# Softplus as one ScalarE function for two rows at a time, and one pair of states read out by two engines

**Profiler page.** One profiled execution on the slowest core, in us unless ns is written; L12 is line 12 of the kernel. 1 busy time (PEld: TensorE's weight loads), 2 busy tenths in 40 slices (PEclk: granted clock), 3 DMA queues, 4 the chain that ended last, 5 costly groups with the idle time before them and its releaser, 6 DMA issues. The chain is left out here.

```text
span 638.9 us, 11327 instructions; the slowest of 8 cores (632.5 to 638.9 us)
## 1 busy us (share of the span) xinstructions
PE 542.6 (85%) x3092; PEld 439.0 (69%) x3092; DVE 547.5 (86%) x751; ACT 438.7 (69%) x970; POOL 477.5 (75%) x223
## 2 busy tenths in 40 slices
PE   2698699779999988999997667897696698999997
PEld 0477589668877677986876655655454487888986
DVE  5384967899999999999999999999995587897764
ACT  1158668988887999789789778687661523484744
POOL 0005995799999999999999999999996364343133
PEclk9799799799999998999998897899796798999999
DMA  7897800002410000530000159000191465132011
GB/s 219 277 247 189 267 1 2 2 1 101 163 38 16 2 17 4 156 108 18 1 18 1 68 178 284 18 1 18 32 291 40 118 170 166 55 100 75 30 37 67
DMA packets 25856, 57.45 MB, mean 90 GB/s; under 512 B 4065, under 2 KB 6529, under 8 KB 25794
## 3 DMA queue, kind: packets, MB, share of 16 engines
q1 hardware_dynamic: 25506, 56.55, 29.5%
q10 hardware_dynamic: 288, 0.18, 0.2%
HBM read 50.28 MB, written 6.44 MB: 89 GB/s over the span
## 5 line engine op out<-in xcount | busy, mean ns | idle before, releaser
L917 POOL TENSOR_TENSOR dbu<-du,bc 128x1024 f32<-128x1024 f32 x128 | 299.2, 2369 | 59.4 <-DVE du L832 59.4
L579 ACT ACTIVATE dA<-dt,c_small 128x256 f32<-128x256 f32 x512 | 213.4, 463 | 46.3 <-DVE hC L771 38.9
L857 DVE TENSOR_TENSOR_SCAN dA<-dA,dbu 128x512 f32<-128x512 f32 x152 | 178.0, 1211 | 4.1 <-POOL dbu L917 3.0
L857 DVE TENSOR_TENSOR_SCAN hS<-dA,dbu 128x512 f32<-128x512 f32 x104 | 121.6, 1204 | 10.8 <-ACT dA L579 8.0
L928 POOL TENSOR_TENSOR hS<-hS,bc 128x1024 f32<-128x1024 f32 x52 | 123.2, 2369 | 7.2 <-DVE hS L857 7.2
L400 PE MATMUL Y<-c_ident,hC 128*128 128x128 f32 x608 | 81.7, 286 | 17.6 <-DVE hC L771 17.6
L771 DVE TENSOR_TENSOR hC<-dA,bc 128x512 f32<-128x512 f32 x152 | 96.2, 673 | 0.3 <-PE Y L400 0.3
L400 PEld LDWEIGHTS Y<-c_ident,hC 128*128 128x128 f32 x608 | 72.8, 148 | 29.0 <-issue 27.5
L400 PE MATMUL Y<-c_ident,hS 128*128 128x128 f32 x416 | 60.0, 294 | 15.3 <-POOL hS L928 15.2
L473 PE MATMUL side<-sh_tile,sh_weights 128*128 128x256 f32 x256 | 63.5, 400 | 9.4 <-ACT dt L655 5.2
L400 PEld LDWEIGHTS Y<-c_ident,hS 128*128 128x128 f32 x416 | 52.5, 153 | 21.5 <-issue 21.0
(11 more groups left out here) (191 smaller groups left out, 808.4 us busy)
## 6 DMA issues: line engine op xcount, KB each, us to landing
bc<-b_scratch SPq DMA_DIRECT2D x31, 512.0 KB, 4.2
ada<-in_adaT SPq DMA_DIRECT2D x8, 512.0 KB, 11.4
sh_tile<-in_x SPq DMA_DIRECT2D x7, 512.0 KB, 7.5
sh_weights<-in_inT SPq DMA_DIRECT2D x6, 512.0 KB, 12.3
c_out_w<-in_outT SPq DMA_DIRECT2D x1, 2048.0 KB, 17.0
o_scratch<-oS SPq DMA_DIRECT2D x8, 256.0 KB, 2.0
c_conv_w<-in_filmW SPq DMA_DIRECT2D x1, 2048.0 KB, 12.5
sh_weights<-in_filmW SPq DMA_DIRECT2D x1, 2048.0 KB, 17.7
```

The costliest lines, as they stand in the source:

```text
L579: last = act.activation(dA[:, q % A_RING, e, :], dt[j % 2][:, e, :], ACT.Exp, scale=C["A"][:, 2 * j + e, n:n + 1])
L857: dve.tensor_tensor_scan(out.rearrange("p e t -> p (e t)"), dA[:, q % A_RING, :, :].rearrange("p e t -> p (e t)"), dbu[(q // 2) % B_RING][ ...
L917: gps.tensor_tensor(dbu[p % B_RING][:, :, :, :], du[j % 2][:, :, :].unsqueeze(1).broadcast_to([P, 2, 2, GT]), bc[:, 0, n:n + 2, :].unsquee ...
```

**Old kernel.**

| what | value |
|---|---|
| time, median of 3 runs | 642.05 us (641.36 to 660.08) |
| profiled execution | 640.46 us, span 638.9 us on core 4 |
| VectorE (DVE) busy | 547.5 us, 86% |
| GpSimd (POOL) busy | 477.5 us, 75% |
| ScalarE (ACT) busy | 438.7 us, 69% |
| TensorE (PE) busy | 542.6 us, 85% |
| table loads of ScalarE | 34, 1283 ns each, 43.6 us |

**Computes.**

```python
dt = jax.nn.softplus(einsum('bsr,dr->bsd', dt_r, dt_proj_w) + dt_proj_b)
A = -jnp.exp(A_log)
def step(h, inp):
    dA = jnp.exp(dt_t[:, :, None] * A)
    h = h * dA + (dt_t * u_t)[:, :, None] * B_t[:, None, :]
    y = jnp.einsum('bdn,bn->bd', h, C_t)
    return (h, y)
y = transpose(ys) + u * D_param
y = y * silu(z)
return einsum('bsd,ed->bse', y, out_proj_w)
```

**Modification.** Softplus becomes one ScalarE function, from the PSUM bank to a tile `step` in SBUF, for two rows one after the other (rows 2 and 3, then rows 0 and 1 of the next group). It has a table of its own, which is loaded before the two rows and changed back after them. The VectorE addition goes. `du` and the copy to `dt` read `step`, at places listed by unit; the PSUM bank is free when the softplus is done. In row 2 the sixth pair changes from G to H: VectorE scans and reads out its first state as in D, and GpSimd reads out the second as in G.

```diff
-KINDS = ["GDGDGDDD", "GDGDGDDD", "GDGDGGDD", "GDGDDDGD"]
+KINDS = ["GDGDGDDD", "GDGDGDDD", "GDGDGHDD", "GDGDDDGD"]
+def vector_states(j, p):
+    return (0,) if KINDS[j][p] == "H" else (0, 1)
+def gpsimd_states(j, p):
+    return slice(1, 2) if KINDS[j][p] == "H" else slice(0, 2)
...
     ("XI", 2, 1, [3, 5, 6, 8]),
-    ("DT", 1, 0, [8]),
     ("O", 0, -1, [9, 9, 9, 9, 10, 10, 10, 10]),
-    ("CV", 2, 1, [11, 11, 11, 14]),
+    ("DT", 2, 0, [11]),
+    ("DT", 3, 0, [11]),
+    ("CV", 2, 1, [12, 12, 12, 15]),
...
-    ("DT", 2, 0, [24]),
...
-    ("DT", 3, 0, [39]),
...
     ("DT", 0, 1, [49]),
+    ("DT", 1, 1, [49]),
...
-    ("DT", 1, 0): [3],
+    ("DT", 2, 0): [3],
+    ("DT", 3, 0): [3],
...
-STEP1, STEP2, DT_AFTER, DU_AFTER, COPY_AFTER = 1, 2, 4, 4, 7
+SOFT_AT = [(13, 0, (2, 3)), (50, 1, (0, 1))]
+SOFT_HEAD = [(4, 0, (2, 3)), (50, 1, (0, 1))]
+DU_AT = [(2, 0, 1), (17, 0, 2), (33, 0, 3), (53, 1, 0)]
+COPY_AT = [(2, 0, 1), (17, 0, 2), (33, 0, 3), (54, 1, 0)]
...
-            take_functions(LOG_EXP)
-            if step == 0:
...
-                act.activation(tmp[:, :], src[:, :], ACT.Abs).then_inc(soft_step, 1)
...
-                act.activation(tmp[:, :], tmp[:, :], ACT.Exp, scale=-1.0).then_inc(soft_step, 1)
...
-                act.activation(tmp[:, :], tmp[:, :], ACT.Ln, bias=1.0).then_inc(soft_step, 1)
+            take_functions(SOFTPLUS)
...
+            wait(act, filled["DT"], nth("DT", j, own))
+            wait(act, du_done, own * 4 + (j - 1))
+            wait(act, dtc_done, own * 4 + (j - 1))
+            act.activation(step[j % 2][:, :], bank[dt_bank(j, at, own)][:, :], ACT.Softplus).then_inc(soft_done, 1)
...
-            dve.scalar_tensor_tensor(src[:, :], src[:, :], 0.0, tmp[:, :], ALU.max, ALU.add).then_inc(dt_done, 1)
...
-            gps.tensor_tensor(h, h, bc[:, 1, n:n + 2, :].unsqueeze(2).broadcast_to([P, 2, 2, GT]), ALU.mult).then_inc(hcP_done, 1)
+            states = gpsimd_states(j, p)
+            h, count = hS[S_SLOT[i]][:, states, :, :], states.stop - states.start
+            gps.tensor_tensor(h, h, bc[:, 1, n + states.start:n + states.stop, :].unsqueeze(2).broadcast_to([P, count, 2, GT]), ALU.mult).then_inc(hcP_done, 1)
```

More of the change, by code:

```diff
@@ L57, in slot_free @@
     return next(k for k in range(i - 1, i - 1 - n, -1) if table[k % n] == table[i]) + 1
-KINDS = ["GDGDGDDD", "GDGDGDDD", "GDGDGGDD", "GDGDDDGD"]
-D_PAIRS = [[p for p, kind in enumerate(kinds) if kind == "D"] for kinds in KINDS]
-G_PAIRS = [[p for p, kind in enumerate(kinds) if kind == "G"] for kinds in KINDS]
+KINDS = ["GDGDGDDD", "GDGDGDDD", "GDGDGHDD", "GDGDDDGD"]
+D_PAIRS = [[p for p, kind in enumerate(kinds) if kind in "DH"] for kinds in KINDS]
+G_PAIRS = [[p for p, kind in enumerate(kinds) if kind in "GH"] for kinds in KINDS]
 D_BASE = [sum(len(D_PAIRS[i]) for i in range(j)) for j in range(5)]
@@ L152 @@
 PARTS = {"Z": 4, "O": 8, "XI": 4, "CV": 4, "XP": 4, "DT": 1, "XN": 1, "FM": 8, "FT": 1}
-A_AFTER = {"XN": 1, "XI": 2, "XP": 3, "O": 4, "DT": 1, "FM": 2, "FT": 1}
-STEP1, STEP2, DT_AFTER, DU_AFTER, COPY_AFTER = 1, 2, 4, 4, 7
+A_AFTER = {"XN": 1, "XI": 2, "XP": 3, "O": 4, "FM": 2, "FT": 1}
+SOFT_AT = [(13, 0, (2, 3)), (50, 1, (0, 1))]
+SOFT_HEAD = [(4, 0, (2, 3)), (50, 1, (0, 1))]
+DU_AT = [(2, 0, 1), (17, 0, 2), (33, 0, 3), (53, 1, 0)]
+COPY_AT = [(2, 0, 1), (17, 0, 2), (33, 0, 3), (54, 1, 0)]
 R_AFTER = 1
@@ L174 @@
 PAIRS = UNITS // 2
-LOG_EXP, SILU = "natural_log_exp_and_others", "silu_and_others"
+LOG_EXP, SILU, SOFTPLUS = "natural_log_exp_and_others", "silu_and_others", "softplus"
 FAR = 1e30
@@ L207, in mamba @@
     uD = sb("uD", [P, 2, GT])
-    tmp = sb("tmp", [P, D])
+    step = [sb(f"step{i}", [P, D]) for i in range(2)]
     zs = [sb(f"zs{i}", [P, GB, 2 * P]) for i in range(2)]
@@ L237, in mamba @@
     filled["FT"] = filled["FM"]
-    xin_done, u_done, xd_done, dt_done, zs_done, og_done = (
-        sem(n) for n in ("xin_done", "u_done", "xd_done", "dt_done", "zs_done", "og_done"))
+    xin_done, u_done, xd_done, soft_done, zs_done, og_done = (
+        sem(n) for n in ("xin_done", "u_done", "xd_done", "soft_done", "zs_done", "og_done"))
     b_first = sem("b_first")
     tap_done = sem("tap_done")
-    soft_step = sem("soft_step")
     du_done, dtc_done, uD_done, dmm_done, yz_done, yt_done, yzf_done = (
@@ L252, in mamba @@
     PER_GROUP = {"Z": 4, "XN": 2, "XI": 4, "CV": 4, "XP": 1, "DT": 4, "O": 2, "FM": 0, "FT": 0}
-    EMPTIED = {"Z": zs_done, "XN": xn_done, "XI": xin_done, "CV": u_done, "XP": xd_done, "DT": dtc_done, "O": og_done, "FM": film_v, "FT": film_v}
+    EMPTIED = {"Z": zs_done, "XN": xn_done, "XI": xin_done, "CV": u_done, "XP": xd_done, "DT": soft_done, "O": og_done, "FM": film_v, "FT": film_v}
     def nth(kind, j, g):
@@ L281, in mamba, with dt_bank @@
     side_base = {at: 2 + sum(len(side_at(i)) for i in range(FIRST, at)) for at in range(FIRST, NG + 1)}
+    def dt_bank(j, at, own):
+        c = [entry[:3] for entry in side_at(at)].index(("DT", j, own - at))
+        return (side_base[at] + c) % BANKS
     def earlier(back, c, at, g, listed):
@@ L298, in bank_freed @@
         j, p = old // NST, old % NST // 2
-        if KINDS[j][p] == "D":
+        if KINDS[j][p] == "D" or KINDS[j][p] == "H" and q % 2 == 0:
             wait(eng, hcD_done, (go * ND + (D_BASE[j] + D_PAIRS[j].index(p))) * 2 + q % 2 + 1)
@@ L394, in _, with accumulate @@
     def _(pe):
-        def accumulate(src):
-            for n in range(2):
+        def accumulate(src, states):
+            for n in states:
                 for k in range(2):
@@ L407, in vector_pair @@
             wait(pe, hcD_done, 2 * (g * ND + (i + 1)))
-            accumulate(hC[C_SLOT[i]]).then_inc(yD_done, 1)
+            accumulate(hC[C_SLOT[i]], vector_states(j, D_PAIRS[j][m])).then_inc(yD_done, 1)
         def gpsimd_pair(g, j, m):
@@ L413, in gpsimd_pair @@
             wait(pe, hcP_done, g * NGP + (i + 1))
-            accumulate(hS[S_SLOT[i]]).then_inc(yP_done, 1)
+            accumulate(hS[S_SLOT[i]], range(2)[gpsimd_states(j, G_PAIRS[j][m])]).then_inc(yP_done, 1)
         def skip_term(g, j):
@@ L633, in soft, with softplus, copy_dt @@
                 last.then_inc(u_done, 1)
-        def softplus(step, j, src, own):
-            take_functions(LOG_EXP)
-            if step == 0:
[L639 to L642, removed]
-                act.activation(tmp[:, :], src[:, :], ACT.Abs).then_inc(soft_step, 1)
-            elif step == 1:
-                wait(act, soft_step, (own * 4 + j) * 3 + 1)
-                act.activation(tmp[:, :], tmp[:, :], ACT.Exp, scale=-1.0).then_inc(soft_step, 1)
-            else:
-                wait(act, soft_step, (own * 4 + j) * 3 + 2)
-                act.activation(tmp[:, :], tmp[:, :], ACT.Ln, bias=1.0).then_inc(soft_step, 1)
-        def copy_dt(j, src, own):
-            wait(act, du_done, own * 4 + (j + 1))
+        def softplus(j, at, own):
+            take_functions(SOFTPLUS)
+            if own == 0 and j == 0:
+                act.wait_ge(init_done, 5)
+            wait(act, filled["DT"], nth("DT", j, own))
+            wait(act, du_done, own * 4 + (j - 1))
+            wait(act, dtc_done, own * 4 + (j - 1))
+            act.activation(step[j % 2][:, :], bank[dt_bank(j, at, own)][:, :], ACT.Softplus).then_inc(soft_done, 1)
+        def copy_dt(j, own):
+            wait(act, soft_done, own * 4 + (j + 1))
             wait(act, dA_ready, own * UNITS + 16 * (j - 1))
             act.activation(dt[j % 2][:, :, :].rearrange("p e (b t) -> p (e b) t", b=GB)[:, :, 1:P],
-                           src[:, :].rearrange("p (e t) -> p e t", t=P)[:, :, 1:P], ACT.Copy).then_inc(dtc_done, 1)
+                           step[j % 2][:, :].rearrange("p (e t) -> p e t", t=P)[:, :, 1:P], ACT.Copy).then_inc(dtc_done, 1)
         def skip_values(g, j, par):
@@ L694, in beside @@
                     act.activation(bc[:, 0, 0:2, :], dA[:, 2, :, :], ACT.Copy).then_inc(b_first, 1)
+                for at_q, d, rows in SOFT_HEAD if at == 0 else SOFT_AT:
+                    if q == at_q and inside(at, d):
+                        for j in rows:
+                            softplus(j, at, g + d)
+                for at_q, d, j in COPY_AT:
+                    if q == at_q and inside(at, d):
+                        copy_dt(j, g + d)
                 for at_q, j in FRONT_U.get(at, []):
@@ L698, in beside @@
                 for (kind, j, d, end, bk, off), of, go in side:
[L699 to L704, removed]
                     for part in range(2 if kind == "XN" else 1):
@@ L768, in readout @@
             wait(dve, yD_done, g * ND + slot_free(i, C_SLOT))
-            for half in range(2):
+            for half in vector_states(j, p):
                 wait(dve, scan_done, g * UNITS + (16 * j + n + half + 1))
                 dve.tensor_tensor(hC[C_SLOT[i]][:, half, :, :], dA[:, k + half, :, :],
-                                  bc[:, 1, n + half, :].unsqueeze(1).broadcast_to([P, 2, GT]), ALU.mult).then_inc(hcD_done, 1)
```

(26 more changed lines are left out.)

**Effect.** The kernel now needs 5.5% more time.

The changed kernel takes 685.4 us (median of 7 runs, 674.11 to 696.24) against 642.05 us (median of 7) for the kernel before on the same chip: the ratio is 1.055, 95% interval 1.0491 to 1.0609. It was forecast at 637 us and is slower. The profiled execution took 674.11 us, with spans of 658.0 to 672.6 us over its cores where the kernel before had 632.5 to 638.9. The time is that of the slowest core, and the cores now lie further apart: the median core is some 25 us longer, the slowest 33.7.

What follows compares the result with a forecast made beforehand. VectorE and GpSimd, both full, were taken to bound the scan loop, GpSimd setting the gain: 4.7 us plus 1 us at the start, 5 to 6 us, less a microsecond for bursts: 642 - 5 = 637 us, range 632 to 642.

Steps and rivals of the forecast that it cites:

- The ring of four decays covers most of a burst: Scan loop: four decays, about 1.7 us each on VectorE, cover most of a 3.8 us ScalarE softplus burst.
- a drained ring: Strongest way to slower: bursts drain the decays, TensorE waits behind a PSUM bank, VectorE stalls 2 us at eight bursts; 652 us.
- GpSimd therefore sets the gain, 4.7 us: Scan loop: GpSimd loses half a readout in each of four groups, saving 4.7 us, against 8.3 us on VectorE.
- the smaller saving: Scan loop: GpSimd and VectorE feed each other, so it shrinks only by the smaller of 4.7 and 8.3 us.
- ScalarE's sum stays the same, off the path: ScalarE: three passes becoming one save 19 us; eight softplus bursts with some fifteen more table loads add 19 us.
- The shorter start: Before the loop: with one softplus pass the first product comes about 2 us earlier, of which 1 us is counted.

**Why the prediction was wrong.**

**The main cause.** The forecast was 637 us, a saving of 5; the measured time is 685.4 against 642.05 us, 5.5% slower in the ratio. At equal granted clock of TensorE the loss is 22 to 31 us. It has two large parts, both of them new waits and neither of them work, and a smaller part for the tables; the split pair adds its own. One part is ScalarE, which stands at the head of a softplus burst waiting for TensorE and makes no decays; the other is VectorE's product `du`, which stands waiting for GpSimd since both its inputs lie in SBUF. Moving the softplus of rows 2 and 3 two units later in ScalarE's list took 14.4 us off the changed kernel, on cores at a mean granted clock of 0.860 to 0.885 of TensorE's full 2.4 GHz, and 10.9 us at 0.885 to 0.905. Taking the second factor of `du` from PSUM in place of SBUF took 10.7 and 8.7 us off. Both together took off 21.1 us at the lower of these clocks, and with Exp in place of Softplus, so that no table changes, 25.6 of the 31.2 us that the changed kernel lost at this clock (683.6 against 652.4 us). At 0.925 to 0.942 the three edits took off 24.3 us (662.8 to 638.5).

**"The ring of four decays covers most of a burst."** This step failed, and by these gains it is the larger of the two parts. The prediction counted a burst as two loads and two functions, 3.8 us, and took one microsecond off the saving for all bursts that show. ScalarE's list is in order, and the softplus at unit 13 of a group's 64 stood ahead of decays that VectorE needed soon, while the step products that it reads stood in TensorE's list behind the output projection. About 430 us ScalarE waited 5.94 us for them and made no decay for 10 us, and VectorE idled 5.58 us; the three bursts at that place cost 12.9 us of VectorE's time. The prediction had named a drained ring as the way to a slower kernel, at 652 us, but with a wait at TensorE for a PSUM bank; what it missed is ScalarE's own wait for TensorE. With the softplus two units later that wait fell to between 1.3 and 5.8 us per core, from between 16.9 and 22.6 us. The idle time of VectorE that ends with a decay and lies ahead of scans that write back into the ring, where the three bursts had told, fell to between 2.5 and 5.2 us per core, from between 12.4 and 18.4. Ahead of the other scans, those that write to SBUF for GpSimd, 16 to 30 us stayed, at clocks near 0.87; what makes those decays late is not shown.

**What was not in the sum: the product's inputs.** This term the prediction put at nothing without a reason. It took away VectorE's addition, at 0.673 us, and left `du` at its old price. But the addition had written its sum into PSUM, and `du` then read one input from PSUM and one from SBUF, 691 ns on every core. In the changed kernel both inputs lie in SBUF, and the same product took 664 to 6667 ns, 1896 in the mean of the core with the longest span: 30.3 us for sixteen, where they had taken 11.1; on the other cores they took 19.5 to 28.3 us. By the timeline it did not work longer; it waited, and each product that began while a GpSimd instruction was running ended 0.55 us after the end of one. Of 128 products 70 waited out the rest of one instruction; 13 waited through two to four that followed each other without a gap, up to 8.67 us, and on the longest core three of these make 15.3 of the 19.3 us. Where the product went first, GpSimd waited: its readout that began 0.22 us after a product of 0.67 us took 2.66 us, not 2.35. With both inputs in SBUF and nothing else of the change, the kernel before became 1.9% slower (interval 1.1 to 2.8), so the wait needs nothing else of it; with one input in PSUM again, the changed kernel's products took 0.69 us each. The page "SBUF — State Buffer" of the Trainium skill states the rule in its section "Who interferes with whom": a VectorE instruction with two SBUF inputs contends with a GpSimd instruction that reads SBUF, and whichever starts first holds the shared ports for the whole instruction. The trace agrees on who waits for whom, and in 115 of 128 products on the length; for the 13 others the measurement decides, since they waited for two to four GpSimd instructions and not one. Why those were passed over is not known.

**"GpSimd therefore sets the gain, 4.7 us."** Wrong. GpSimd was busy for all of a stretch of 89 us, but VectorE for 86.89 of it, and the prediction took the loop to follow the smaller saving. With the split pair alone in the kernel before, GpSimd had 5 us less to do, as priced (half a readout took 1.27 us against 1.18 assumed), and yet the kernel was 0.59% slower (interval 0.21 to 0.98), about 4 us. The pair adds 2.5 us of work to VectorE by the price in the prediction; GpSimd's saving came back as idle time before its readouts, 14.2 us against 6.1 us on a core before. Why the loss is over 2.5 us was not taken apart; on the two cores of that run at the highest clock, ScalarE's decays ended 15.9 and 19.3 us of VectorE's idle time against 8.8 to 12.3 before.

**"ScalarE's sum stays the same, off the path."** The prices were right: a softplus took 0.597 us against about 0.6 assumed, there were fifteen more loads of 1.283 us, and ScalarE's busy time in the profile went from 438.7 to 439.6 us. That it was equal said nothing of where the work stood. The loads were the smaller part: with Exp in the place of Softplus the kernel gained 2.4 us at clocks of 0.925 to 0.942 and 7.1 and 11.4 us at the two lowest, and on top of the two other edits 4.5 us. What the loads cost alone is not shown, as the wait for TensorE grew from between 16.9 and 18.5 us on the cores of the changed kernel to 25.2 us on that kernel's core with the longest span, and the products took longer too.

**The shorter start.** The first product began at 52.97 us; the addition ahead of it had begun at 53.85 before. The product itself had begun at 54.65, so on the cores with the longest spans that step held with 1.7 us against 2 assumed, and it was lost in the rest.

**What stays open.** How the loss divides between the two large parts is known only roughly. The changed kernel was not run on the chip of these two edits. On the few cores of the runs behind the ratios, at 0.885 to 0.905, the gains are 3.4 us (product from PSUM, six cores against six), 4.7 us (softplus later, six against six) and 16.9 us (both, three against six). How the 24 us at 0.925 to 0.942 divide was not measured. Beside the split pair, some microseconds at the lowest clock (5.6 us, with all three edits) remain, about as much as the pair alone cost there (6.3 us).

**What to carry to other kernels.**

When an intermediate moves from PSUM to SBUF, look at every VectorE instruction that reads it: with both inputs in SBUF beside a busy GpSimd, an operation of 0.69 us took 1.2 to 1.9 us in the mean of a core and 8.7 at most. Price a burst on an in-order engine by the wait at its head as well as by its work: see what stands ahead of its input in the other engine's list, and whether the ring behind it is that deep; two units in the order of one list were worth some 11 to 14 us here. When two engines feed each other and both are nearly full, do not hand work from one to the other on the sum of busy times alone: 5 us taken from GpSimd here made the kernel 4 us slower.

**What the runs showed of the hardware.**

A VectorE product with both inputs in SBUF that began while a GpSimd instruction was running ended 0.55 us after the end of a GpSimd instruction, mostly of that one: of 128 products in the changed kernel 70 got in there, and the GpSimd instruction behind took 2.8 us for 2.35. But 13 were passed over by one to three more GpSimd instructions that followed without a gap, and took 4.35 to 8.67 us. In the other order GpSimd lost some 0.3 us (2.66 us for 2.35). With one input in PSUM the same product took 0.69 us each time, whatever GpSimd did. Cores of one program differed in mean granted TensorE clock between 0.80 and 0.96 from run to run, and the kernel before, on cores at 0.860 to 0.885, took 652.4 us where it took 635.1 us at 0.942 to 0.965, 17 us less.
